# One operation for q, k and v of a tile, two sets of them, and the third attention's padded values a unit ahead

**Trace summary.** How to read it: one execution, slowest core, us unless ns; L and a number is a source line. 1 busy time by engine, 2 the same in 40 slices (tenths; PEclk the granted TensorE clock), 3 DMA queues, 4 the chain that set the end, 5 groups by cost and what they waited for, 6 DMA issues and landing times.

```text
span 1427.6 us, 27186 instructions
## 1 busy us (share of the span) xinstructions
PE 1166.2 (82%) x9362; PEld 835.4 (59%) x9362; DVE 1044.9 (73%) x2899; ACT 727.0 (51%) x1186; POOL 423.7 (30%) x639
## 2 busy tenths in 40 slices
PE   5989898999987777758677878687779888888887
PEld 3666667888863333337444444576667445557776
DVE  7888875666666777736778998778886676768886
ACT  4445433333334666646476777443434566654442
POOL 5545441000033342212545554213122233201110
PEclk9999998999995999978798999798899899999999
DMA  8000000000000000000000000000000000000001
GB/s 344 1 1 1 1 1 0 0 0 0 0 1 1 1 1 0 1 1 1 1 1 1 0 1 2 1 1 1 1 1 2 1 3 0 2 2 1 1 1 30
DMA packets 5846, 14.64 MB, mean 10 GB/s; under 512 B 240, under 2 KB 4464, under 8 KB 5360
## 3 DMA queue, kind: packets, MB, share of 16 engines
q1 hardware_dynamic: 5744, 13.33, 2.5%
HBM read 12.28 MB, written 1.05 MB: 9 GB/s over the span
## 4 chain that ended last, share of the span: by engine, by line
issue 33%; PE 30%; DVE 18%; DVEq 6%; POOLq 5%; ACT 5%; POOL 4%; ACTq 0%
PE PS L1899 5%; PE PS L1908 3%; PE PS L1290 2%; PE PS L1203 2%; PE PS L1118 2%; POOL trs L416 2%; PE PS L1095 2%; PE PS L1487 1%; DVE w_l0f L2421 1%; PE PS L1224 1%; PE PS L1117 1%; PE PS L1230 1%; DVE sbuf L2089 1%; DVE h L1961 1%; DVE mx L2182 1%
## 5 line engine op out<-in xcount | busy, mean ns | idle before, releaser
L2182 DVE TENSOR_REDUCE mx<-PS 128x2 f32<-128x512 f32 (+1 forms) x256 | 155.1, 620 | 73.7 <-PE PS L1234 32.9
L737 ACT ACTIVATE w_l0f<-PS 128x512 f32<-128x512 f32 (+1 forms) x256 | 136.8, 543 | 96.1 <-PE PS L1241 46.7
L414 POOL TENSOR_TENSOR tve<-tmv,eps 128x2 f32<-128x2 f32 x64 | 14.7, 229 | 496.4 <-DVE tmv L1970 297.2
L1899 PE MATMUL PS<-hT_padded,w_l0f 128*128 128x256 f32 x512 | 122.2, 385 | 0.0
L1899 PEld LDWEIGHTS PS<-hT_padded,w_l0f 128*128 128x128 f32 x512 | 94.7, 194 | 11.0
L1027 ACT ACTIVATE sg<-PS 128x512 f32<-128x512 f32 x64 | 38.2, 597 | 120.3 <-PE PS L1899 120.3
L1658 PE MATMUL PS<-w_l2f,y 128*128 128x128 f32 x512 | 75.8, 295 | 18.7 <-ACT y L900 9.5
L1658 PEld LDWEIGHTS PS<-w_l2f,y 128*128 128x128 f32 x512 | 71.3, 208 | 26.7 <-ACT y L900 16.3
L2421 DVE SCALAR_TENSOR_TENSOR w_l0f<-w_l0f 128x768 f32<-128x768 f32 x64 | 67.5, 1055 | 17.8 <-ACT w_l0f L812 16.5
L3083 DVE TENSOR_TENSOR y<-sg,PS 128x512 f32<-128x512 f32 x64 | 43.9, 687 | 49.9 <-ACT sg L1027 42.6
L1908 PE MATMUL PS<-w_l0f,y 128*128 128x128 f32 x512 | 69.0, 278 | 6.1 <-DVE y L3083 6.1
(11 more groups left out here) (499 smaller groups left out, 3309.5 us busy)
## 6 DMA issues: line engine op xcount, KB each, us to landing
w_l0f<-in_l0f SPq DMA_DIRECT2D x1, 3076.0 KB, 17.7
w_l2f<-in_l2f SPq DMA_DIRECT2D x1, 2214.0 KB, 18.8
w_l3f<-in_l3f SPq DMA_DIRECT2D x1, 1736.0 KB, 22.6
w_l0a<-in_l0a SPq DMA_DIRECT2D x1, 960.0 KB, 7.6
result<-X SPq DMA_DIRECT2D x1, 896.0 KB, 4.6
X<-in_x SPq DMA_DIRECT2D x1, 768.0 KB, 10.9
PT<-in_cbf SPq DMA_DIRECT2D x1, 640.0 KB, 8.7
w_l1f<-in_l1f SPq DMA_DIRECT2D x1, 582.0 KB, 14.8
```

Of the source, the lines that this page charges most:

```text
L737: act.activation(P8[:, hh % 8, 0:width], PS[:, hh % 2, 0:width], ACT.Exp, scale=SM_SCALE).then_inc(a["pt"], 1)
L1899: ins = pe.matmul(PS[:, 2 * (c % 2) + g, b * L:(b + 1) * L], w("l0f", "w1")[:, at:at + P], hT[:], start=True, stop=True)
L2182: dve.tensor_reduce(mx[:, hh, 0:nm], PS[:, 2 + hh % 2, 0:nm * keys].rearrange("p (t k) -> p t k", t=nm), AX.X, ALU.max).then_inc(a["mx"], 1)
```

**Old kernel.**

| what | value |
|---|---|
| median of three runs | 1428.1 us |
| the profiled execution: its own time | 1429.44 us |
| the profiled execution: span | 1427.6 us |
| mean granted TensorE clock | 0.922 |
| TensorE matmuls busy | 1166.2 us (82%) |
| VectorE busy | 1044.9 us (73%), 2899 instructions |
| ScalarE busy | 727.0 us (51%) |
| GpSimd busy | 423.7 us (30%) |
| 775 to 800 us (third attention): VectorE, matmuls, ScalarE, GpSimd | 21.98, 19.97, 17.81, 12.96 us of 25 |
| 497 to 521 us (second attention): the same | 17.80, 18.31, 16.22, 8.37 us of 24 |

**Task.**

```python
x = x + _layernorm(_L1_attn_ref(_layernorm(x), ...))     # second attention
...
x = x + _layernorm(_L2_attn_ref(_layernorm(x), ...))     # third attention

def _L1_attn_ref(x, Wqkv, bqkv, Wout, bout):             # 16 heads of 8, sequence 256
    qkv = (x @ Wqkv.T + bqkv).reshape(B, S, H, 3 * dk).transpose(2, 0, 1, 3)
    q, k, v = jnp.split(qkv, 3, axis=-1)
    scores = jnp.einsum('hbqd,hbkd->hbqk', q, k) * scale
    attn = jax.nn.softmax(scores, axis=-1)
    o = jnp.einsum('hbqk,hbkd->hbqd', attn, v)
    return o.transpose(1, 2, 0, 3).reshape(B, S, D) @ Wout.T + bout

def _L2_attn_ref(x, W_attn, W_proj):                     # 16 heads of 8, sequence 256
    q, k, v = jnp.split(x @ W_attn, 3, axis=-1)          # then split into heads
    att = jnp.einsum('bhid,bhjd->bhij', q, k) * (1.0 / math.sqrt(hd))
    att = jnp.where(causal[None, None], att, -jnp.inf)
    att = polymax(att)      # 0 below -100, linear to 0, x**2 + 1 above, all divided by 1000
    y = jnp.einsum('bhij,bhjd->bhid', att, v)
    return y.transpose(0, 2, 1, 3).reshape(B, T, C) @ W_proj
```

**Change tried.** q, k and v get one buffer of shape (3, tile and head, 8), in two sets, the second in a part of H1 that is unused at that time. One operation takes all three of a tile out of PSUM (in the second attention with the bias, 384 columns). In the third attention v is no longer multiplied by 1e-3 there; normalise does it. VA is made for unit i+1 in iteration i, after the queries are split, into the set of that unit's parity, and for unit 0 ahead of the loop. The matmuls of values read VAs[par]; the calls that only pass the new argument on are left out of the diff.

```diff
@@ -145,7 +145,8 @@
         cb = sb("cb", [P, CHUNKS, 512])
         sbuf = sb("sbuf", [P, CHUNKS, 512])
 
-        qf, kf, vf = (sb("qf", [P, T * NH, HD]), sb("kf", [P, T * NH, HD]), sb("vf", [P, T * NH, HD]))
+        qkv0 = sb("qkv0", [P, 3, T * NH, HD])
+        qf, kf, vf = (qkv0[:, n] for n in range(3))
         QS, KS = sb("QS", [P, T * NH, SLOT], BF16), sb("KS", [P, T * NH, SLOT], BF16)
         QT, KT = sb("QT", [P, NH // 2, L], BF16), sb("KT", [P, NH // 2, L], BF16)
         VA = sb("VA", [P, T, NH, VW])
...
@@ -161,7 +162,9 @@
         QTs, KTs = (QT[:], turned(wA)), (KT[:], turned(wB))
         QSs = (QS[:], flat2[:, 0:T * NH * SLOT // 2].bitcast(BF16).rearrange("p (n s) -> p n s", s=SLOT))
         VAs = (VA[:], flat2[:, T * NH * VW:2 * T * NH * VW].rearrange("p (t a w) -> p t a w", t=T, a=NH))
-        vfs = (vf[:], cb_flat[:, 4 * 384:4 * 384 + T * NH * HD].rearrange("p (n d) -> p n d", d=HD))
+        qkvs = (qkv0[:], H1[:].rearrange("p n d -> p (n d)")[:, NB * T * D - 3 * T * D:]
+                .rearrange("p (k n d) -> p k n d", k=3, d=HD))
+        vfs = tuple(b[:, 2] for b in qkvs)
         PN = [W["l0f"][:, 768 * n:768 * (n + 1)] for n in range(NH // 2)]
 
 
...
@@ -461,11 +465,12 @@
                             pool.wait_ge(a["ld"], (i + 3) * LOADS[l])
                             pool.wait_ge(a["tr"], (i + 2) * COPIES[l])
                             pool.sem_inc(pool_turn, 1)
-                            split_keys(pool, l)
+                            of = par if l == L1_ATTN else 0
+                            split_keys(pool, l, of)
                             if not isinstance(i, int) or i >= 0:
                                 pool.wait_ge(a["mtr"], 2 * i + 2)
                             pool.sem_inc(pool_turn, 1)
-                            split_queries(pool, l, par)
+                            split_queries(pool, l, par, of)
                         if isinstance(i, int) and i == NB and l == L3_ATTN:
                             head_rstd(head0[L3_FFN] + 2)
                         if within(i, -1):
...
@@ -478,10 +483,10 @@
 
                     def values_for(u, par):
                         pool.wait_ge(a["ld"], (u + 1) * LOADS[l])
-                        if not isinstance(u, int) or u > 0:
-                            pool.wait_ge(a["pv"], u * QUADS)
+                        if not isinstance(u, int) or u > 1:
+                            pool.wait_ge(a["pv"], (u - 1) * QUADS)
                         pool.sem_inc(pool_turn, 1)
-                        pool.tensor_copy(VA[:, :, :, 0:HD],
+                        pool.tensor_copy(VAs[par][:, :, :, 0:HD],
                                          vfs[par].rearrange("p (t a) d -> p t a d", t=T)).then_inc(a["va"], 1)
 
                     mine = range(T * NG - POOL_GROUPS, T * NG)
...
@@ -515,14 +520,13 @@
                             pool.wait_ge(a["ld"], (i + 2) * LOADS[l])
                             pool.wait_ge(a["tr"], (i + 1) * COPIES[l])
                             pool.sem_inc(pool_turn, 1)
-                            split_keys(pool, l)
+                            split_keys(pool, l, 1 - par)
                         last, behind = isinstance(i, int) and i == NB - 1, isinstance(i, int) and i == NB
                         if last:
                             state_rstds(0)
-                        if within(i, 0):
-                            values_for(i, par)
                         if within(i, 1):
-                            split_queries(pool, l, 0)
+                            split_queries(pool, l, 0, 1 - par)
+                            values_for(i + 1, 1 - par)
                         if last:
                             state_rstds(1)
                             state_rstds(2)
...
@@ -1485,7 +1490,7 @@
                                     hh = g * HG + j
                                     c = 384 * (hh % 2) + kt * L
                                     ins = pe.matmul(PS[j * VW:(j + 1) * VW, 4 + g // 2, at + q0:at + L],
-                                                    VA[:, kt, hh, :], slots[hh // 2][:, c:c + L - q0],
+                                                    VAs[par][:, kt, hh, :], slots[hh // 2][:, c:c + L - q0],
                                                     start=n == 0 and kt == 0, stop=n == 1 and kt == 1,
                                                     tile_position=(0, j * VW), skip_group_check=True)
                         ins.then_inc(a["pv"], 1)
...
@@ -2163,16 +2168,16 @@
 
                     def load_qkv(u, t, par, bank=7):
                         dve.wait_ge(a["qkv"], u * LOADS[l] + (t + 1))
+                        if l == L1_ATTN:
+                            three = lambda b: b.rearrange("p (k f) -> p k f", k=3)
+                            dve.tensor_tensor(qkvs[par][:, :, t * NH:(t + 1) * NH, :].rearrange("p k n d -> p k (n d)"),
+                                              three(PS[:, bank, 0:3 * D]), three(w(name, "bqkv")), ALU.add).then_inc(a["ld"], 1)
+                            return
                         at = 0
-                        for dst, width in ((qf[:], D), (kf[:], nk * HD), (vfs[par], nk * HD)):
-                            flat = dst.rearrange("p n d -> p (n d)")
-                            if l == L1_ATTN:
-                                ins = dve.tensor_tensor(flat[:, t * width:(t + 1) * width], PS[:, bank, at:at + width],
-                                                        w(name, "bqkv")[:, at:at + width], ALU.add)
-                            else:
-                                ins = dve.tensor_copy(
-                                    flat[:, 0:T * width].rearrange("p (t f) -> p t f", t=T),
-                                    PS[:, 7, 0:T * (D + 2 * HD)].rearrange("p (t f) -> p t f", t=T)[:, :, at:at + width])
+                        for dst, width in ((qf, D), (kf, nk * HD), (vfs[par], nk * HD)):
+                            ins = dve.tensor_copy(
+                                dst.rearrange("p n d -> p (n d)")[:, 0:T * width].rearrange("p (t f) -> p t f", t=T),
+                                PS[:, 7, 0:T * (D + 2 * HD)].rearrange("p (t f) -> p t f", t=T)[:, :, at:at + width])
                             at += width
                         ins.then_inc(a["ld"], 1)
 
...
@@ -2402,18 +2407,15 @@
                         if t == 0 and (not isinstance(u, int) or u > 1):
                             dve.wait_ge(a["va"], u - 1)
                         dve.wait_ge(a["qkv"], u * LOADS[l] + (t + 1))
-                        at = slice(t * NH, (t + 1) * NH)
-                        dve.tensor_copy(qf[:, at], PS[:, bank, 0:D].rearrange("p (a d) -> p a d", d=HD))
-                        dve.tensor_copy(kf[:, at], PS[:, bank, D:2 * D].rearrange("p (a d) -> p a d", d=HD))
-                        dve.tensor_scalar(vfs[par][:, at], PS[:, bank, 2 * D:3 * D].rearrange("p (a d) -> p a d", d=HD),
-                                          1e-3, None, ALU.mult).then_inc(a["ld"], 1)
+                        dve.tensor_copy(qkvs[par][:, :, t * NH:(t + 1) * NH, :].rearrange("p k n d -> p k (n d)"),
+                                        PS[:, bank, 0:3 * D].rearrange("p (k f) -> p k f", k=3)).then_inc(a["ld"], 1)
 
                     def normalise(u):
                         dve.wait_ge(a["otr"], u + 1)
                         O = PS[:, 4:6, :].rearrange("p b (g t j r) -> p t (b g) j r", g=2, t=T, j=HG)
                         ov = osb[:].rearrange("p t (g j d) -> p t g j d", g=NH // HG, j=HG)
                         for t in range(T):
-                            ins = dve.tensor_copy(ov[:, t], O[:, t, :, :, 0:HD])
+                            ins = dve.tensor_scalar(ov[:, t], O[:, t, :, :, 0:HD], 1e-3, None, ALU.mult)
                         ins.then_inc(a["o"], 1)
 
                     def weights(u, p):
...
@@ -3003,11 +3005,8 @@
 
                         dve.wait_ge(behind["qkv"], LOADS[L2_ATTN])
                         for t, bank in ((0, 4), (1, 7)):
-                            at = slice(t * NH, (t + 1) * NH)
-                            part = lambda n: PS[:, bank, n * D:(n + 1) * D].rearrange("p (a d) -> p a d", d=HD)
-                            dve.tensor_copy(qf[:, at], part(0))
-                            dve.tensor_copy(kf[:, at], part(1))
-                            dve.tensor_scalar(vf[:, at], part(2), 1e-3, None, ALU.mult).then_inc(behind["ld"], 1)
+                            dve.tensor_copy(qkv0[:, :, t * NH:(t + 1) * NH, :].rearrange("p k n d -> p k (n d)"),
+                                            PS[:, bank, 0:3 * D].rearrange("p (k f) -> p k f", k=3)).then_inc(behind["ld"], 1)
 
                     state_stats(1)
                     dve.drain()
...
@@ -3093,10 +3092,9 @@
 
                         for t in range(T):
                             dve.wait_ge(AT[L1_ATTN]["qkv"], t + 1)
-                            for n, dst in enumerate((qf, kf, vf)):
```

(24 more changed lines are left out.)

**Outcome.** The edit saved 0.73% of the run time.

| | before | after |
|---|---|---|
| median (runs) | 1428.75 us (8) | 1419.4 us (8) |
| lowest to highest | 1425.82 to 1430.36 | 1412.55 to 1422.09 |
| profiled execution: time, span | 1429.44, 1427.6 us | 1419.12, 1417.3 us |
| mean granted TensorE clock, profiled | 0.922 | 0.923 |

The ratio of the times is 0.9927, with a 95% interval of 0.9904 to 0.995: 10.4 us of 1428.75, and 7 to 14 us by the interval. The forecast was 1422.2 us, with 1418.0 to 1427.0 as its range.

A forecast was written before the change was run, and what follows sets the result against it. The prediction took DVE's PSUM copies, in turns with TensorE, and TensorE's unit 0 wait for GpSimd's VA to lie on the path. Gains of 2.8 + 3.1 = 5.9 us gave 1422.2 us, range 1418.0 to 1427.0.

The forecast's parts named there:

- The price of the copies: Second and third attention: one copy per tile instead of three saves 0.12 us, 3.8 us over 32 tiles, counted as 2.8.
- this discount: Copies in both attentions: 2.8 us counted of 3.8, as TensorE and ScalarE hide part of it in some units.
- In later units VA was no longer what TensorE waited for.: Third attention, units after unit 0: no wait for VA claimed, so the gain from making VA ahead comes once.
- The term of 3.1 us for one unit: Third attention, unit 0: with VA made ahead TensorE waits only for DVE's weights, ending at 705.57 instead of 708.7.
- The way to the other side: DVE and GpSimd lengthen each other's operations: 12 stretched by 0.5 us, 6 us, giving 1431 us; slower by over 0.2% 0.06.
- The multiplication by 1e-3: Third attention: it moves from a copy into a copy of the same shape and costs nothing.

**Why the prediction came out right, and which step missed.**

The main cause of the measured gain is that VA, the padded values of a unit in the third attention, is made a unit ahead in a second buffer, so that TensorE no longer waits until GpSimd has split the next unit's keys and then copied VA. That part alone, with three copies for a tile as before, took the kernel from 1426.75 to 1422.51 us, ratio 0.9964 (0.995 to 0.9978), 5.1 us of the 10.4 that the whole change measured. The rest came with the single copy of a tile's q, k and v, but only together with the first: alone it makes the kernel 6.3 us slower (1.0044, 1.0014 to 1.0074).

- **Direction and size.** 1422.2 us was forecast, 5.9 us less; 1419.4 us was measured, within the range of 1418.0 to 1427.0, a gain of 10.4 us by the ratio. The gain was underrated by more than two fifths, in both of its terms, so the side was foreseen and the size was not.
- **The price of the copies.** The step was: three copies of 128 elements take 0.67 us, one of 384 takes about 0.56, so 0.12 us less a tile. It held for one tile: the operation takes 0.55 us, and in the second attention, at the same granted clock of 0.93, the units became 0.23 to 0.32 us shorter (23.65 to 23.40, 24.12 to 23.89, 23.77 to 23.45), two tiles each; one of 23.64 lost 0.13. The rest of the 2.8 us there came mostly in one period at a changed clock, 24.12 us at 0.81 against 22.73 at 0.85. The sum counted 2.8 us of the 3.8 that 32 tiles give, as part would be hidden; this discount had no row behind it.
- **The step that failed: "In later units VA was no longer what TensorE waited for."** TensorE did wait for it, in four more units. The profile named VA as the releaser in unit 0 alone (4.28 us) and wrote "issue" beside 4.00 us in unit 1, 1.24 in unit 2, 0.94 in unit 5 and 1.06 in unit 6; the end of GpSimd's copy 0.1 us ahead of TensorE's start gives the true releaser. In unit 1 the keys ahead of VA were late as well: their first cast took 2.68 us, against 0.94 in units 2 to 4. With VA of unit 0 alone made ahead, the kernel gained 2.0 us (0.9986, 0.9972 to 0.9999) and unit 1 kept its 4.00 us; with all units ahead it gained 5.1. The term of 3.1 us for one unit was thus right for its unit (its period fell by 3.3) and left out a second of the same size (26.93 to 23.46 us, at a granted clock of 0.94 before and 1.00 after, so the clock has a part in it; with VA ahead alone, also at 1.00, it is 23.72 us).
- **A term that the sum didn't have: what the parts do to each other.** The sum added the two parts as if each kept its worth alone. It doesn't. With the single copies and one VA, DVE's operations follow one another without a gap while GpSimd's first cast of the keys waits, and the cast takes 2.68 us in place of 0.94 in units 1 to 4; TensorE then waits 3.87 us for VA in each of them, with a period of 27.24 us. With VA made ahead TensorE has no such wait, and the period of units 2 to 4 is 23.8 us. Where DVE is made to wait for that cast, the copies alone are faster than the kernel before too (0.996, 0.9941 to 0.9978). Read from two separate comparisons, the copies are worth 0.9927 / 0.9964 = 0.9963, 5.3 us, once VA is ahead, against the 2.8 us forecast; the intervals of the two just touch, so this number is rough. The profiled executions agree with it: with VA ahead in both, the single copies shorten the second attention by 3.0 us (142.52 to 139.49, from the load of unit 1 to that of unit 7) and the third by 2.2 (142.1 to 139.9, six periods), though some of these periods ran at different granted clocks.
- **The way to the other side.** It named DVE and GpSimd running over each other and lengthening each other's operations, up to 1431 us. This is what makes the copies alone slower, at 1436 us, though by one cast of GpSimd a unit and not by DVE's operations. In the full change it has lost its path to TensorE: unit 1 has a cast of 2.68 us after the change as well, and its period is 23.46 us.
- **The multiplication by 1e-3**, moved into normalise, was priced at nothing: two operations took 0.49 us together before and after.
- **What stays open.** Why DVE leaves no gap in four units running when the copies stand alone was not shown; the kernel before had such a unit once, unit 1. Whether the second set of VA pays by letting the queries be split 0.8 us sooner or by freeing GpSimd from the value products of the unit before was not told apart. With VA in one set but ahead of the keys the waits went and the time was still that of before (0.999, 0.9975 to 1.0004), since the keys then began 3.1 us behind the load in place of 0.9.

**What to carry to other kernels.**

A wait that a profile puts down to "issue" is worth a look at what ended within 0.1 us ahead of it on any engine: where an instruction waited 4.28 us in one round of a loop for a named releaser, a wait of 4.00 us in the next round is likely the same one. A small gain on one engine can be lost more than once over where that engine then leaves no gap in which another used to get in, and the delay can come back for several rounds while a single buffer carries it to a third engine (here four rounds of 3.87 us); test each half of a change alone before adding their gains. A second buffer gives its worth by what no longer has to be done in order, and reordering on one buffer may only move the wait.

**What the runs showed of the hardware.**

- The same GpSimd cast of 128x768 took 0.83 us where DVE stood still (at 775.49 us with VA ahead of the keys in one set), 0.94 us where DVE was at work on h and a gap followed, and 2.68 us where DVE's operations followed one another unbroken (the last part of h, then two of 0.95 us); it wasn't let in between two of them and ended 0.69 us after the last. Where it started 0.28 us behind DVE's start on h, and not 0.33 or more, it was first: it took 0.82 us, and h 1.18 us in place of 0.59.
- DVE pays as well: its operation on 128x768 took 0.95 us undisturbed and up to 1.86 us where GpSimd was at work.
- Three DVE copies from PSUM of 128 elements, 0.28 us each, started 0.20 us apart, so joining them saved 0.12 us and not the 0.29 that the durations (3 x 0.28 against 0.55) suggest.
- The kernel with the copies alone had two kinds of runs, around 1423 us and around 1437, so the times of one program can fall into two groups. Only a run of the longer kind was profiled; that the others lack the long units is likely, but not shown.
